# Splitting the expert weights between the first expert blocks of a transformer layer with a mixture of experts

### Which function is being tuned?

```python
def _L0_ffn_ref(x, ln_w, ff_ln_w, wq, wk, wv, wo, wg, w1, w3, w2):
    ...
    x = x + o @ wo
    h = _rms(x, ff_ln_w)
    logits = h @ wg                                   # 16 experts
    topv, topi = jax.lax.top_k(logits, TOP_K)         # TOP_K = 4
    gate = jax.nn.softmax(topv, -1)
    ...
    weights = jnp.zeros_like(logits).at[bidx, sidx, topi].set(gate)
    a = jax.nn.silu(jnp.einsum('bsd,edh->bseh', h, w1)) * jnp.einsum('bsd,edh->bseh', h, w3)
    y = jnp.einsum('bseh,ehd->bsed', a, w2)
    moe = jnp.einsum('bsed,bse->bsd', y, weights)
    return x + moe
x = L0_attn_hidden_states                             # 4 x 512 x 256
x = x + _L0_attn_ref(_layernorm(x, axis=-1), ...)     # latent attention, 32 heads
x = x + _L0_ffn_ref(_layernorm(x, axis=-1), ...)      # grouped attention, then the experts
```

### What was edited?

`route` splits only part of the weights: the high parts of experts 0 to 7 and the low parts of experts 0 and 1. The other high parts (8 to 15) are made one a step in the blocks 0 to 7 of `experts_sorted`, the other low parts (2 to 15) one a step in the blocks 0 to 13. The count of blocks of each expert is raised to at least one, so block s belongs to an expert no greater than s, and TensorE waits at block s for the low part of expert s. For this the first four bodies (16 blocks) are written out with constant waits, where only the first one was. The wait for the last load of w2 moves from the end of `route` to the projection of block 8. The four residual additions on GpSimd move from blocks 0 to 3 to blocks 16 to 19. The semaphores of the latent attention are cleared in the grouped attention and given back after it.

```diff
...
 N_ROUNDS = B * ROUNDS
 CAP = B * S
 BLOCKS = (B * S * TOPK + E * (P - 1)) // P
+SPLIT_HI, SPLIT_LO = E // 2, 2
 MASKED = -1.0e30
 BIG = 3.0e38
 LN_EPS, MLA_EPS, FFN_EPS = 1e-5, 1e-6, 1e-5
...
             sp.wait_ge(totalled, 1)
             sp.dma_start(*w2_last).then_inc(w2_loaded, 16)
             sp.wait_ge(h_stored, 16 * GROUPS)
-            sp.wait_ge(w2_loaded, 16)
 
         @block.gpsimd
         def _(pool):
...
 
             def split_hi(g):
                 act.wait_ge(w_loaded[g], 32)
-                for e in range(4 * g, 4 * g + 4):
+                for e in range(4 * g, min(4 * g + 4, SPLIT_HI)):
                     nc.scalar.activation(w13[0][:, e], w13[1][:, e].bitcast(F32), ACT.Copy).then_inc(w_hi_done, 1)
 
             def copies(g):
...
             split_hi(1)
             act.wait_ge(shifted_done, 1)
             nc.scalar.activation(shifted[:], shifted[:], ACT.Exp).then_inc(exped, 1)
-            act.wait_ge(blocks_read, 2 * GROUPS)
-            split_hi(2)
-            split_hi(3)
 
         @block.vector
         def _(dve):
...
                     nc.vector.scalar_tensor_tensor(out=h[:, t, :], in0=x_res[:, t, :], scalar=rms[:, t:t + 1], in1=ff_w[:],
                                                    op0=ALU.mult, op1=ALU.mult).then_inc(h_done, 1)
 
-            def split_lo(g):
-                for e in range(4 * g, 4 * g + 4):
+            def split_lo():
+                for e in range(SPLIT_LO):
                     dve.wait_ge(w_hi_done, e + 1)
                     nc.vector.tensor_tensor(w13[1][:, e], w13[1][:, e].bitcast(F32), w13[0][:, e].bitcast(F32), ALU.subtract)
 
...
                 then(nc.vector.tensor_copy(counts[:], ps_total))
                 then(nc.vector.tensor_tensor(picked, along(counts[:], E), across(starts[:, 0:E], E), ALU.is_gt))
                 then(nc.vector.tensor_reduce(n_blocks[:], picked, AX_X, ALU.add))
+                then(nc.vector.tensor_scalar(n_blocks[:], n_blocks[:], 1.0, 1.0, ALU.max, ALU.mult))
                 then(nc.vector.tensor_tensor(picked, behind, across(n_blocks[:], E), ALU.mult))
                 then(nc.vector.tensor_reduce(skipped[:], picked, AX_X, ALU.add))
 
...
             for g in range(GROUPS):
                 place_blocks(g)
             experts_of_blocks()
-            split_lo(0)
+            split_lo()
             row_lists()
-            split_lo(1)
             gate()
-            split_lo(2)
-            split_lo(3)
-
-
-def experts_sorted(nc, sems, x_res, ident, w13, w2, gates, token_row, out_row, table, h_rows, expert_rows, x1_dram, out):
+
+        return w_loaded, w2_loaded
+
+
+def experts_sorted(nc, sems, x_res, ident, w13, w_loaded, w2, w2_loaded, gates, token_row, out_row, table, h_rows, expert_rows, x1_dram, out):
+
 
 
 
...
         TRIPS = -(-BLOCKS // BODY_E)
         LAST = BLOCKS - BODY_E * (TRIPS - 1)
         AHEAD = 3
+        FIRST = E // BODY_E
         rows = [sb(f"rows{c}", [P, D]) for c in range(BODY_E)]
         xt_hi, xt_lo = ([sb(f"xt_{n}{r}", [P, D], F32R) for r in range(2)] for n in ("hi", "lo"))
         silu, a, at = ([sb(f"{n}{r}", [P, H]) for r in range(2)] for n in ("silu", "a", "at"))
...
         x1_loaded, x1_added, stored, passed = (sems(n) for n in ("x1_loaded", "x1_added", "stored", "passed"))
         x_turned, x_hi_done, x_lo_done, up, silued, mixed = (sems(n) for n in ("x_turned", "x_hi_done", "x_lo_done", "up", "silued", "mixed"))
         a_turned, a_done, down, y_done, combined = (sems(n) for n in ("a_turned", "a_done", "down", "y_done", "combined"))
+        w_hi_done, w_lo_done = sems("w_hi_done"), sems("w_lo_done")
         parts = [(0, 4), (4, 8), (8, 12), (12, 14), (14, 15), (15, 16)]
         taken_done = [sems(f"taken_done{n}") for n in range(len(parts))]
         block = ctx.enter_context(nc.Block())
...
         def trips(eng, body):
 
             body(0, None, 0)
-            with eng.Fori(0, TRIPS - 2) as j:
-                body(eng.snap(j + 1), j, eng.snap(j * BODY_E + BODY_E))
+            for i in range(1, FIRST):
+                body(i, i - 1, i * BODY_E)
+            with eng.Fori(0, TRIPS - 1 - FIRST) as j:
+                body(eng.snap(j + FIRST), eng.snap(j + FIRST - 1), eng.snap(j * BODY_E + FIRST * BODY_E))
             body(TRIPS - 1, TRIPS - 2, (TRIPS - 1) * BODY_E)
 
         def blocks_of(last):
             return range(LAST if last else BODY_E)
+
+        def early(base, c):
+
+            return base + c if isinstance(base, int) and base + c < E else None
 
         def is_block(base, c, last):
             return not last or c < LAST
...
             for s in range(BLOCKS):
                 if s + AHEAD < BLOCKS:
                     gather(s + AHEAD)
-                if s < B:
-                    pool.wait_ge(x1_loaded, 16 * (s + 1))
-                    xr = x_res[:, NT * s:NT * s + NT, :].rearrange("p t d -> p (t d)")
+                if E <= s < E + B:
+                    b = s - E
+                    pool.wait_ge(x1_loaded, 16 * (b + 1))
+                    xr = x_res[:, NT * b:NT * b + NT, :].rearrange("p t d -> p (t d)")
                     nc.gpsimd.tensor_tensor(xr, xr, x1[:], ALU.add).then_inc(x1_added, 1)
                 if s >= 2:
                     scatter(s - 2)
...
                 pe.wait_ge(x_lo_done, base + (c + 1))
                 if not isinstance(base, int) or base + c >= 2:
                     pe.wait_ge(mixed, base + (c - 1))
+                s = early(base, c)
+                if s is not None and s >= SPLIT_LO:
+                    pe.wait_ge(w_lo_done, s - SPLIT_LO + 1)
                 n = 0
                 for k in range(KT):
                     for x, wt in ((xt_hi, 0), (xt_hi, 1), (xt_lo, 0)):
...
                 pe.wait_ge(a_done, base + (c + 1))
                 if not isinstance(base, int) or base + c >= 2:
                     pe.wait_ge(y_done, base + (c - 1))
+                if early(base, c) == 8:
+                    pe.wait_ge(w2_loaded, 16)
                 for k in range(H // P):
                     last = nc.tensor.matmul(ps_y[c % 2][:, 0:D], at[c % 2][:, P * k:P * k + P], w2[:, e, k, :],
                                             start=(k == 0), stop=(k == H // P - 1))
...
                     act.wait_ge(down, base + (c - 1))
                 nc.scalar.activation(at[c % 2][:], ps_a[c % 2][:, 0:H], ACT.Copy).then_inc(a_done, 1)
 
+            def split_hi(s):
+                e = SPLIT_HI + s
+                act.wait_ge(w_loaded[e // 4], 32)
+                nc.scalar.activation(w13[0][:, e], w13[1][:, e].bitcast(F32), ACT.Copy).then_inc(w_hi_done, 1)
+
             rows_hi(0, 0)
 
             def body(i, j, base):
...
                         rows_hi(c + 1, base)
                     if not first or c:
                         copy_a(c - 1, base)
+                    s = early(base, c)
+                    if s is not None and SPLIT_HI + s < E:
+                        split_hi(s)
 
             trips(act, body)
             gate(BLOCKS - 1, 0)
...
                 if stores is not None:
                     dve.wait_ge(y_stored[c % BODY_E], stores)
                 nc.vector.tensor_copy(y[c % BODY_E][:], ps_y[c % 2][:, 0:D]).then_inc(y_done, 1)
+
+            def split_lo(s):
+                e = SPLIT_LO + s
+                if e >= SPLIT_HI:
+                    dve.wait_ge(w_hi_done, e - SPLIT_HI + 1)
+                nc.vector.tensor_tensor(w13[1][:, e], w13[1][:, e].bitcast(F32), w13[0][:, e].bitcast(F32), ALU.subtract).then_inc(w_lo_done, 1)
 
             rows_lo(0, 0)
 
...
                         keep(c - 2, base, stores)
                     elif not first:
                         keep(c - 2, base, dve.snap(j * 16) if not isinstance(j, int) else j * 16)
+                    s = early(base, c)
+                    if s is not None and SPLIT_LO + s < E:
+                        split_lo(s)
 
             trips(dve, body)
             for s in range(BLOCKS - 2, BLOCKS):
...
         fills = [(h_rows[0:1], mask[0:1, 0:D])]
         x_again = (x_res[:], hbm["L0_attn_hidden_states"].rearrange("b (j p) d -> p (b j) d", p=P))
 
+        second = ctx.enter_context(ExitStack())
         with ExitStack() as layer, ExitStack() as first:
             w = {n: sb(n, [P, NH * P], F32R, layer) for n in ("w1hi", "w1lo", "w2hi", "w2lo")}
             w |= {n: sb(n, [P, NH // 2, D], F32R, layer) for n in ("vohi", "volo")}
             latent_scratch = {"x1": x1_rows, "q_src": dram("lq", [B, P, 3, S]), "k": dram("lk", [B, P, 2, S]), "v": dram("lv", [B, P, NT, KVLR])}
             lw, li = Sems(nc, first, "lw"), Sems(nc, first, "li")
-            la = Sems(nc, ctx, "la")
+            la = Sems(nc, second, "la")
             latent_tiles = AttentionInputs(nc, layer, la, "la", 3, 2, 1)
             with ExitStack() as inputs:
                 sources = LatentSources(nc, inputs, li)
...
```

(7 more changed lines are left out.)

### Where does the old version spend its time?

How to read it: one execution, slowest core, us unless ns; L and a number is a source line. 1 busy time by engine, 2 the same in 40 slices (tenths; PEclk the granted TensorE clock), 3 DMA queues, 4 the chain that set the end, 5 groups by cost and what they waited for, 6 DMA issues and landing times. The chain is left out here.

```text
span 2244.2 us, 47973 instructions
## 1 busy us (share of the span) xinstructions
PE 2015.1 (90%) x13206; PEld 1620.7 (72%) x13207; DVE 1466.3 (65%) x4547; ACT 1232.1 (55%) x3635; POOL 1002.0 (45%) x1526
## 2 busy tenths in 40 slices
PE   6869999999999999969699999999999995399992
PEld 5658887888888788857577778777787775367771
DVE  2766676666666676649577777777777767733335
ACT  3446666666666666644366666666666663233330
POOL 0124444444343444434355555555555551166661
PEclk9689999999999999999899999999999996599996
DMA  9140000000000000016600100100010005132225
GB/s 252 52 144 1 0 14 21 0 0 14 21 0 0 23 12 0 0 60 195 204 20 16 38 14 16 37 16 19 14 35 19 16 8 190 59 94 87 89 87 208
DMA packets 77780, 117.48 MB, mean 52 GB/s; under 512 B 13025, under 2 KB 57442, under 8 KB 77090
## 3 DMA queue, kind: packets, MB, share of 16 engines
q1 hardware_dynamic: 65794, 91.98, 13.4%
q0 software_dynamic: 7584, 20.72, 3.0%
q10 hardware_dynamic: 4352, 4.20, 0.6%
HBM read 78.73 MB, written 38.14 MB: 52 GB/s over the span
## 5 line engine op out<-in xcount | busy, mean ns | idle before, releaser
L680 POOL TENSOR_SCALAR la_probs<-la_probs,la_inverse 128x512 f32<-128x512 f32 (+3 forms) x512 | 262.9, 532 | 407.3 <-DVE la_inverse L981 407.3
L680 POOL TENSOR_SCALAR ga_probs<-ga_probs,ga_inverse 128x512 f32<-128x512 f32 (+3 forms) x512 | 263.0, 533 | 255.1 <-DVE ga_inverse L981 253.1
L973 DVE CUSTOM_DVE_ANT_0 la_probs<-la_ps_s,mask 128x512 f32<-128x512 f32 (+3 forms) x512 | 240.5, 489 | 200.1 <-PE la_ps_s L745 187.0
L973 DVE CUSTOM_DVE_ANT_0 ga_probs<-ga_ps_s,mask 128x512 f32<-128x512 f32 (+3 forms) x512 | 235.6, 483 | 150.6 <-PE ga_ps_s L745 149.3
L876 ACT ACTIVATE ga_probs<-ga_probs,ga_neg_max 128x512 f32<-128x512 f32 (+3 forms) x512 | 285.1, 557 | 60.9 <-DVE ga_neg_max L973 60.9
L876 ACT ACTIVATE la_probs<-la_probs,la_neg_max 128x512 f32<-128x512 f32 (+3 forms) x512 | 286.2, 559 | 28.9 <-DVE la_neg_max L973 28.8
L745 PE MATMUL la_ps_s<-la_keys,la_qt_hi 128*128 128x512 f32 (+3 forms) x1024 | 257.5, 339 | 6.5 <-DMA la_keys<-scratch_lk 4.9
L760 PE MATMUL ga_ps_t<-ident,ga_probs 128*128 128x128 f32 x1280 | 206.3, 276 | 1.5 <-ACT ga_probs_t L885 0.5
L760 PE MATMUL la_ps_t<-ident,la_probs 128*128 128x128 f32 x1280 | 202.7, 273 | 1.7 <-POOL la_probs L680 0.8
L667 POOL TENSOR_TENSOR ga_q_tok<-ga_rot_a,ga_rot_b 128x512 f32<-128x512 f32 x128 | 163.9, 1280 | 87.3 <-DVE ga_rot_b L956 87.3
L745 PE MATMUL ga_ps_s<-ga_keys,ga_qt_hi 128*128 128x512 f32 (+3 forms) x512 | 178.5, 361 | 16.3 <-DVE ga_neg_max L973 16.2
(11 more groups left out here) (315 smaller groups left out, 5198.2 us busy)
## 6 DMA issues: line engine op xcount, KB each, us to landing
ga_keys<-scratch_fk SPq DMA_DIRECT2D x32, 256.0 KB, 2.6
w_lo<-in_L_ffn_w SPq DMA_DIRECT2D x8, 1024.0 KB, 11.2
w_lo<-scratch_expert_rows SPq DMA_DIRECT2D x3, 2048.0 KB, 12.6
lw_raw_o<-in_L_attn_o_w SPq DMA_DIRECT2D x8, 512.0 KB, 11.6
x_res<-in_L_attn_hidden_states SPq DMA_DIRECT2D x2, 2048.0 KB, 20.9
ga_values<-scratch_fv SPq DMA_DIRECT2D x32, 128.0 KB, 2.0
lw_raw_q<-in_L_attn_q_b_w SPq DMA_DIRECT2D x8, 384.0 KB, 6.3
lw_raw_q<-in_L_attn_q_b_w SPq DMA_DIRECT2D x16, 192.0 KB, 7.0
```

The lines of the kernel that those rows point to most:

```text
L680: last = nc.gpsimd.tensor_scalar(pr, pr, inverse[k % P_RING][:, c:c + 1], 1.0, ALU.mult, ALU.mult)
L973: nc.vector.tensor_tensor_reduce(out=probs[k % P_RING][:, P_OFF[q]:P_OFF[q] + nk], in0=ps_s[(3 * k + n) % 2][:, col:col + nk], in1=mask[:, ...
```

### What were the times without the change?

| | before |
|---|---|
| time, median of 3 | 2243.46 us (2243.02 to 2253.35) |
| the profiled execution: its time, its span | 2246.81 us, 2244.2 us |
| TensorE busy | 2015.1 us (90%) |
| VectorE busy | 1466.3 us (65%) |
| ScalarE busy | 1232.1 us (55%) |
| GpSimd busy | 1002.0 us (45%) |
| mean granted TensorE clock | 0.945 |

### Did it help?

Faster: a run takes 0.66% less time than it did.

| | before | after |
|---|---|---|
| time, median of 5 | 2245.38 us (2243.02 to 2253.35) | 2232.47 us (2227.16 to 2236.97) |
| the profiled execution: its time, its span | 2246.81, 2244.2 us | 2227.16, 2225.4 us |
| mean granted TensorE clock | 0.945 | 0.953 |

The ratio is 0.9934, 95% interval 0.9911 to 0.9956: 12.9 us less by the medians, 10 to 20 us by the interval. The median before is of five runs here; the 2243.46 us above is of three of them.

The account below looks back on a forecast made before the run. It took VectorE's splits to bound the routing stage and TensorE the expert blocks. Sum: 2243.5 - 16.1 (splits) + 0.2 (block counts) + 1 (w2 load) = 2228.6 us, stated as 2229, range 2224 to 2236.

Parts of the forecast that it names:

- 16.1 us leave the path, 0.2 us come back: Routing stage: 14 low-part splits leave VectorE's path (16.1 us), the maximum on block counts adds 0.2; expert stage starts 15.9 earlier.
- That TensorE was idle during all the splits: Routing stage before the expert blocks: the 16 low-part splits run on VectorE (4.62, 4.61, 9.16 us) with TensorE idle.
- The splits cost nothing between the blocks, at most 2 us: Expert blocks: VectorE has 1.80 us idle for a 1.15 us split; nothing counted, at most 2 us if copies delay a SiLU.
- The room on ScalarE: Expert blocks: ScalarE was assumed to have room for about 1 us too.
- GpSimd's four residual additions, moved to later blocks, are a swap, about 5 us of waits each way: Additions moved from blocks 0 to 3 to 16 to 19: TensorE waits about 5 us for rows either way.
- The load of w2 slows the first gathers by 1 us: Start of the expert stage: the second load of w2, no longer waited for, may slow the first gathers by about 1 us.
- The forecast's worst case: Expert stage: late additions stall TensorE 10 us, its clock costs 5, unrolled blocks and splits 5 more; about 2247 us.

### Why was the prediction right?

The time was forecast at 2229 us (2224 to 2236), faster by more than 0.5%, and was 2232.47 us, 0.4 to 0.9% faster by the interval. The main cause is the one it named: **14 of 16 low-part splits left VectorE's chain ahead of the first expert block, which made the routing stage 15.9 us shorter (93.8 to 77.8 us), and they cost nearly nothing where they went.** With all splits put back into the routing stage and the rest of the change kept, that stage took 93.8 us and the kernel 1.0002 (0.9987 to 1.0018) of the time before: nothing else in the change gains by itself. The moved wait for the last load of w2 helps once the splits are gone. The load landed at about 1931.2 us, 2.0 us after VectorE's last instruction of the routing stage, so with the wait at its old place 1.4 to 2.0 of the 15.9 us would have stayed on the path. This is an estimate from the load's 7.0 us in the kernel before, with no gather beside it, and its 7.6 us in the changed kernel; no run tests it.

- *16.1 us leave the path, 0.2 us come back.* Right: 15.9 us by the traces, of which 0.15 us is a shorter way from the first gather to the first turn of rows. It could be read off the timeline before, since TensorE sat idle for 23.5 us until the first rows arrived at 1954.97, and VectorE ran the last 9.16 us of splits right up to the end of the stage (1949.9), when GpSimd's first gather followed at 1950.97. The engines start the expert stage together, so the last engine of the routing stage sets it. That TensorE was idle during all the splits was read too widely: it worked until 1931.5, beside the first 2.4 us of the first four splits (4.62 us from 1929.10). The two splits left in the stage are of that group.
- *The splits cost nothing between the blocks, at most 2 us.* Right within its bound: with the splits cut from 1024 to 16 columns the expert stage took 262.5 us and with all of them back in the routing stage 261.2, against 263.0 in the changed kernel, so 0.5 to 1.8 us by single traces. A block is bound by TensorE at 2.9 us; VectorE had 1.80 us idle in it and got a split of 1.22. The room on ScalarE was assumed and not read. It was narrow: with a copy of 1.05 us in the block it waited only 0.19 us for the product before its next SiLU. Half a microsecond more work there would have delayed the SiLU by some 0.3 us; whether the block would have grown by it is not shown.
- *GpSimd's four residual additions, moved to later blocks, are a swap, about 5 us of waits each way.* That the waits move with them was right, the size was off in the changed kernel: TensorE waited 7.9 us for rows at blocks 16 to 19 against 5.0 us at blocks 0 to 3 before, and the whole expert stage is 2.1 us longer. I took the cost from the early blocks, but there TensorE ran part of the time at the low clock (granted 0.50 until 1960 us and 0.77 to 1965 before), at which a block is longer and the row supply falls behind less. That this is the reason was only argued. With the additions back at blocks 0 to 3 the waits were 6.1 us and the stage 260.4 us; with the additions at blocks 16 to 19 and the splits in the routing stage they were 6.3 and 261.2 us. Between these values, each of one trace, the 2.1 us can't be put down to one part of the change, and it stays open.
- *The load of w2 slows the first gathers by 1 us.* Wrong, and it left out what the moved wait gives: from the first gather to the first turn of rows it took 4.00 us before (1950.97 to 1954.97) and 3.85 us after (1930.21 to 1934.06), though the load landed only 1 us after that gather was issued. This term of the sum was too large by that 1 us.
- *The sum.* 14.9 us were forecast, the stages give 15.9 - 2.1 = 13.8 us, and the medians 12.9 us. The two missed terms, 1 us too much for the gathers and 2.1 us too little for the expert stage, partly cancel, which is luck. Of the 3.9 us between the sum (2228.6) and the measured time, 1.9 us are the time before, which was 2243.5 in the forecast and 2245.38 as the median of five. The forecast's worst case (a stall of 10 us, 5 us for the clock, 5 us for bodies and splits) was added up wrong: on top of 2228.6 it gives 2248.6 us, not 2247. Its stall and the fall of the clock did come, with 7.9 us of waits instead of 10.

The low clock behind the stall is in the traces: TensorE was busy 1.73 us of the five before 2000 us, and in the next five the granted clock was 0.56, with most of it at the lower level of 1.2 GHz; with the additions four blocks apart the clock stayed at 1.00 (2.4 GHz) there. That run puts a price on the stall: the expert stage fell by 9.5 us (263.0 to 253.5) for 6.1 us less waiting (7.9 to 1.8), so some 3.4 us were lost beside the waits. Most of it is in the slower products: behind the wait of 3.60 us a product took 0.63 us instead of 0.39, and the block from 1998.28 us took 5.4 us where the one from 1991.64 took 3.0. The remaining 1 us stays open. The Trainium skill (TensorE: Matmul & The Clock Gate, section "HAM oscillation — how this bites in real kernels") describes this pattern, in which a wait for data re-throttles the array and the work behind it runs cold; by that rule, this trace agrees.

The stall itself existed before the change and was moved by it, not removed: before, TensorE waited 4.1 us ahead of one block, and the granted clock was 0.60 from 1975 to 1980 us. Spacing the four additions four blocks apart, so that each load lands while GpSimd goes on gathering and GpSimd can catch up after each, brought the kernel to 2220.61 us, 0.9902 (0.9869 to 0.9934) of the time before.

### What carries over to other kernels?

Work that must be done before the first step of a pipeline, but is needed piece by piece, belongs into the idle time of the steps; read the room of each engine in one steady step before moving it (here 1.80 us of VectorE for a piece of 1.22, and 1.05 us of ScalarE that left 0.19). An engine that feeds the pipeline, here GpSimd with its gathers, should not get side work in successive steps that makes its own step longer than the pipeline's (here 6.84 us against 2.9): when such work is moved, space it so that its load lands and the engine catches up in between, or the stall moves with it. When work leaves a stage, look for the next thing that the stage waits for, here a load that landed 2 us later, and move that wait as well. When traces scatter by as much as 10.8 us ahead of the changed part, cut the traces at common events and compare stages.

### What was not expected of the hardware?

GpSimd's scatter took 1.18 us while the full splits ran on VectorE beside it, in 12 of the blocks (1.18 to 1.19), and 0.99 to 1.01 us with the splits cut to 16 columns. The timeline after, then that of the kernel with the short splits:

```profile
1959.77 0.97 POOL L1775 DMA_INDIRECT ex_rows<-scratch_h_rows,token_row  x1 [0.31 <-issue]
...
1960.29 1.22 DVE L1946 TENSOR_TENSOR w_lo<-w_lo,w_hi 128x1024 fp32r<-128x1024 f32 x1
...
1961.19 1.18 POOL L1781 DMA_INDIRECT scratch_expert_rows<-ex_y,out_row  x1 [0.45 <-issue]
```

```profile
1959.92 0.99 POOL L1781 DMA_INDIRECT scratch_expert_rows<-ex_y,out_row  x1 [0.62 <-issue]
```

The scatter begins 0.32 us before the split has ended and is 0.19 us longer; the gather, which began before the split and overlapped it by 0.45 us, kept its 0.97. The Trainium skill (SBUF — State Buffer, section "Who interferes with whom") says that a VectorE instruction with two SBUF inputs contends with a GpSimd instruction that reads SBUF; these two runs agree with that, though they don't show which read it was. It cost nothing here, as GpSimd had 0.4 us to spare in the block.

With the additions back at blocks 0 to 3 the splits met them, and both sides show it in that kernel's timeline: a split that began within an addition took 2.63 us, and the gather behind the addition, which began within the split, 1.77 us. The moved additions keep the two apart, though the expert stage was not longer for it (260.4 us).

```profile
1940.03 2.38 POOL L1793 TENSOR_TENSOR x_res<-x_res,ex_x 128x1024 f32<-128x1024 f32 x1
...
1940.88 2.63 DVE L1946 TENSOR_TENSOR w_lo<-w_lo,w_hi 128x1024 fp32r<-128x1024 f32 x1
...
1942.58 1.77 POOL L1775 DMA_INDIRECT ex_rows<-scratch_h_rows,token_row  x1 [0.16 <-issue]
```
